# One attention-and-projection layer on eight cores: both output projections for one half of the tokens, then for the other

**Profiler page.** How to read it: one execution, slowest core, us unless ns; L and a number is a source line. 1 busy time by engine, 2 the same in 40 slices (tenths; PEclk the granted TensorE clock), 3 DMA queues, 4 the chain that set the end, 5 groups by cost and what they waited for, 6 DMA issues and landing times.

```text
span 3209.1 us, 51306 instructions; the slowest of 8 cores (3185.5 to 3209.1 us)
## 1 busy us (share of the span) xinstructions
PE 3027.0 (94%) x20314; PEld 1565.1 (49%) x20314; DVE 691.8 (22%) x944; ACT 1434.6 (45%) x1455; POOL 202.4 (6%) x393
## 2 busy tenths in 40 slices
PE   7999999999999899999999999999999986999993
PEld 2344444344444466666666666664444443444441
DVE  1111111556656100000000000001100463100033
ACT  2332331000000699999999999990000243000032
POOL 2000100000000100000000000000010000010100
PEclk9999999999999999999999999999999998999996
DMA  9733552244434742322222222305444797243389
GB/s 159 118 60 60 83 93 49 40 66 72 73 66 79 136 71 47 67 47 54 47 54 47 54 54 47 54 15 96 103 135 143 205 270 236 93 146 122 139 243 292
DMA packets 85566, 323.83 MB, mean 101 GB/s; under 512 B 12360, under 2 KB 17624, under 8 KB 79192
## 3 DMA queue, kind: packets, MB, share of 16 engines
q0 software_dynamic: 40400, 194.60, 32.4%
q1 hardware_dynamic: 44936, 125.95, 12.8%
HBM read 401.83 MB, written 113.25 MB: 161 GB/s over the span
## 4 chain that ended last, share of the span: by engine, by line
PE 79%; DMA 9%; ACT 5%; DVE 4%; issue 2%; POOL 0%; SPq 0%; DVEq 0%; ACTq 0%; POOLq 0%
PE ps L598 21%; PE ps L478 14%; PE ps L446 14%; PE ps L490 12%; PE ps L375 12%; ACT probs L955 5%; DMA xb<-x_tm 4%; DMA xb<-x1d 2%; DVE tm L759 1%; DMA X<-x_l 1%; DMA out<-yl 1%; PE ps L351 1%; PE ps L608 1%; PE ps L271 1%; PE ps L453 1%
## 5 line engine op out<-in xcount | busy, mean ns | idle before, releaser
L955 ACT ACTIVATE probs<-ps,negc 128x1024 bf16<-128x1024 f32 x1024 | 1040.9, 1114 | 48.2 <-PE ps L478 45.5
L598 PE MATMUL ps<-ring,QA 128*128 128x512 bf16 x4096 | 921.0, 381 | 0.9 <-DVE QA L746 0.9
L490 PEld LDWEIGHTS ps<-VA,probs 128*128 128x128 bf16 x8192 | 544.6, 97 | 299.3 <-issue 69.8
L490 PE MATMUL ps<-VA,probs 128*128 128x129 bf16 x8192 | 640.5, 220 | 38.8 <-DVE tm L759 38.7
L598 PEld LDWEIGHTS ps<-ring,QA 128*128 128x128 bf16 x4096 | 399.7, 98 | 479.0 <-issue 9.6
L478 PE MATMUL ps<-QA,KT 128*128 128x512 bf16 x2048 | 608.5, 378 | 8.5 <-ACT probs L955 3.6
L446 PE MATMUL ps<-X,WQ 128*128 128x512 bf16 x2048 | 449.9, 381 | 0.0
L975 ACT ACTIVATE cst<-ps 128x512 f32<-128x512 f32 x96 | 57.1, 598 | 604.8 <-PE ps L608 604.8
L446 PEld LDWEIGHTS ps<-X,WQ 128*128 128x128 bf16 x2048 | 199.6, 98 | 242.8 <-issue 7.1
L942 ACT ACTIVATE qsq<-QA 128x1024 bf16<-128x1024 bf16 x32 | 33.8, 1057 | 455.8 <-DVE QA L729 455.8
L683 DVE TENSOR_REDUCE red<-WQ 128x128 f32<-128x4096 bf16 x32 | 228.3, 7135 | 0.0
(11 more groups left out here) (142 smaller groups left out, 1169.6 us busy)
## 6 DMA issues: line engine op xcount, KB each, us to landing
ring<-wfd POOLq DMA_DIRECT2D x96, 512.0 KB, 9.3
X<-x_l POOLq DMA_DIRECT2D x64, 512.0 KB, 20.5
WQ<-wq_l POOLq DMA_DIRECT2D x32, 1024.0 KB, 10.0
wfd<-wf_l POOLq DMA_DIRECT2D x64, 512.0 KB, 6.3
ring<-wo_l POOLq DMA_DIRECT2D x32, 512.0 KB, 20.8
wfd<-wo_l POOLq DMA_DIRECT2D x32, 512.0 KB, 6.4
xb<-x_tm SPq DMA_DIRECT2D x32, 512.0 KB, 12.2
xb<-x1d SPq DMA_DIRECT2D x32, 512.0 KB, 11.5
```

The lines of the kernel that those rows point to most:

```text
L490: ins = pe.matmul(acc(ps, j), s["probs"][:, n % 4, j * 128:(j + 1) * 128], s["VA"][:, h // 8, kc, 0:129], start=(kc == 0 and j % 3 == 0), ...
L598: ins = pe.matmul(ps[:, bank, :], s["QA"][:, 4 * kg + kb, blk], s[f"ring{n % NR}"][:, kb, :], start=(kg == 0 and kb == 0), stop=False, ski ...
L955: sc.activation(s["probs"][:, n % 4, :], halves(ps, 2 * (n % 2)), AF.Exp, bias=s["negc"][:, n // 32:n // 32 + 1], scale=SCALE).then_inc(m[ ...
```

**Old kernel.**

| what | value |
|---|---|
| time, median of 3 runs | 3202.69 us (3200.03 to 3497.87) |
| the profiled execution's own time | 3210.68 us |
| its span, slowest core | 3209.1 us (cores 3185.5 to 3209.1) |
| mean granted clock of the cores | 0.982 to 0.986 |
| TensorE busy | 3027.0 us, 94% |
| ScalarE / VectorE busy | 1434.6 us, 45% / 691.8 us, 22% |
| HBM read / written | 401.83 MB / 113.25 MB |

**Reference program.**

```python
def _layernorm(x, axis=-1, eps=1e-5):
    m = jnp.mean(x, axis=axis, keepdims=True)
    v = jnp.var(x, axis=axis, keepdims=True)
    return (x - m) / jnp.sqrt(v + eps)

# x: [2, 4096, 4096] f32; 32 heads of 128, K and V of 4 heads
def attn(x, Wq, bq, Wk, bk, Wv, bv, Wo, bo):
    ...
    attn = jax.nn.softmax(scores, axis=-1)
    out = jnp.einsum('bghst,bhtd->bghsd', attn, V)
    ...
    return out @ Wo.T + bo

def ffn(h, W, b, A, B, gate_w, gate_b):
    out = h @ W.T + b
    # a softmax gate picks one rank r of (8, 16, 32, 64) for each token
    # and h @ A[:r].T @ B[:, :r].T is added
    ...

x = x + _layernorm(attn(_layernorm(x), ...))
x = x + _layernorm(ffn(_layernorm(x), ...))
```

**Patch.** The order of units becomes: w = 0 for blocks 0 to 3, w = 0 for blocks 4 to 7, w = 1 for blocks 0 to 3, w = 1 for blocks 4 to 7, 32 units each. Every weight tile is loaded twice, 256 loads in place of 128; of w = 0 the first 16 tiles come from f32 with a cast in each pass, and all others from the copy wfd, now 112 tiles. The norm of a block e (0 to 15, eight for each projection) is attached to unit `norm_from(e)` and works beside the next half's units, one block in four units; for the last four blocks it is one in two units. Where a norm's steps stand in each engine's program is now counted from that unit. Besides, the first two sums over WQ are taken in another order, and TensorE and VectorE wait for the constants only where they are first read.

```diff
-    t["wfd"] = nc.dram_tensor("wfd", [96, 128, 2048], BF16, kind="Internal").ap()
+    t["wfd"] = nc.dram_tensor("wfd", [112, 128, 2048], BF16, kind="Internal").ap()
...
 def unit(u):
-    w, r = divmod(u, 64)
-    if r < 48:
-        return w, r // 8, r % 8
-    return w, 6 + r % 2, (r - 48) // 2
+    half, r = divmod(u, 32)
+    if r < 24:
+        return half // 2, r // 4, 4 * (half % 2) + r % 4
+    return half // 2, 6 + r % 2, 4 * (half % 2) + (r - 24) // 2
+def tile_of(u, kg):
+    return 64 * (u // 32) + 8 * unit(u)[1] + kg
+def last_unit(e):
+    return 32 * (e // 4) + 25 + 2 * (e % 4)
+def norm_from(e):
+    return 32 * (e // 4) + 25 + (2 if e >= 12 else 4) * (e % 4)
+NORM_AT = {norm_from(e): e for e in range(16)}
...
-    sync_projection(q, t, s, m, 0)
-    sync_projection(q, t, s, m, 1)
+    q.wait_ge(m["pv"], 1024)
+    for i in range(3):
+        sync_load_x(q, t, s, m, i)
+    for u in range(128):
+        sync_unit(q, t, s, m, u)
+    for part in range(4):
+        sync_norm_part(q, t, s, m, 15, part)
...
+def sync_load_y(q, t, s, m, e, part):
+    k = e % 8
+    c = 24 * (e // 4) + 4 * (2 * part + 1) + k % 4
+    q.wait_ge(m[f"c_st{c % 2}"], 16 * (c // 2 + 1))
+    if e >= 2:
+        if e < 10:
+            q.wait_ge(m["xn"], 4 * (e - 2) + part + 1)
+        q.wait_ge(m[f"{'x1_st' if e < 10 else 'o_st'}{k % 2}"], 64 * (((e - 2) % 8) // 2 + 1))
+    q.dma_start(out=y_part(s, k, part), in_=t["y1d" if e < 8 else "y2d"][k, :, part_cols(part)]
+                ).then_inc(m[f"y_in{k % 2}{part}"], 16)
+def sync_load_x(q, t, s, m, i):
+    e, p = divmod(i, 4)
+    if e >= 8:
+        q.wait_ge(m[f"x1_st{e % 2}"], 64 * (e % 8 // 2 + 1))
+    q.dma_start(out=s[f"xb{i % 3}"], in_=t["x_tm" if e < 8 else "x1d"][e % 8, :, part_cols(p)]
+                ).then_inc(m[f"xs_in{i % 3}"], 16)
+def sync_norm_part(q, t, s, m, e, part):
+    i = 4 * e + part
+    q.wait_ge(m["add"] if e < 8 else m["fadd"], i % 32 + 1)
+    q.dma_start(out=t["x1d" if e < 8 else "out"][e % 8, :, part_cols(part)], in_=y_part(s, e % 8, part)
+                ).then_inc(m[f"{'x1_st' if e < 8 else 'o_st'}{e % 2}"], 16)
+    if i + 3 < 64:
+        sync_load_x(q, t, s, m, i + 3)
+    if e % 4 in (1, 2) and part < 3:
+        sync_load_y(q, t, s, m, e + 1, part)
...
+def sync_unit(q, t, s, m, u):
     w, j, tb = unit(u)
...
+    if j < 6:
+        c = store_of(u)
+        q.wait_ge(m["uev"], u + 1)
+        q.dma_start(out=t["y1d" if w == 0 else "y2d"][tb, :, j * 512:j * 512 + 512],
+                    in_=s["cst"][:, c % 2, :]).then_inc(m[f"c_st{c % 2}"], 16)
+    if u % 32 in (19, 20):
+        for part in range(2):
+            sync_load_y(q, t, s, m, 4 * (u // 32) + u % 32 - 19, part)
+    if u % 32 in (24, 25):
+        sync_load_y(q, t, s, m, 4 * (u // 32) + u % 32 - 24, 2)
...
+    for back in (1, 2):
+        if u - back in NORM_AT:
+            for part in (2 * back - 2, 2 * back - 1):
+                sync_norm_part(q, t, s, m, NORM_AT[u - back], part)
...
-    tensor_q_sum(pe, s, ps, m, 0)
     for n in range(HEADS):
         bank = 2 * (n % 2)
         pe.wait_ge(m[f"wq_in{n % 3}"], 16 * (n // 3 + 1))
...
             for c in range(2):
                 pe.matmul(ps[:, bank + c, :], s["WQ"][:, n % 3, kb, :], s["X"][:, c, kb, :],
                           start=(kb == 0), stop=False, skip_group_check=True)
-        if n + 1 < HEADS:
+        if n == 0:
+            tensor_q_sum(pe, s, ps, m, 0)
+        elif n + 1 < HEADS:
             tensor_q_sum(pe, s, ps, m, n + 1)
         pe.wait_ge(m["qws_ev"], n + 1)
         pe.wait_ge(m[f"bq_in{n % 4}"], 16 * (n // 4 + 1))
...
             ins = pe.matmul(ps[:, bank + c, :], s["WSQ"][:, n % 4, :], s["MS"][:, c, :],
                             start=False, stop=True, skip_group_check=True)
         ins.then_inc(m["q_acc"], 1)
+        if n == 0:
+            tensor_q_sum(pe, s, ps, m, 1)
...
+def tensor_between(pe, s, ps, m, u, kg):
+    for e in range(8):
+        at = 8 * (u - norm_from(e) - 3) + kg
+        if at in (6, 9, 12, 15):
+            tensor_turn_x(pe, s, ps, m, e, at // 3 - 2)
+        elif at == 17:
+            tensor_gate(pe, s, ps, m, e)
+        elif at == 28:
+            tensor_turn_u(pe, s, ps, m, e)
...
-        n = 64 * w + 8 * j + kg
-        if tb == 0:
+        n = tile_of(u, kg)
+        if tb % 4 == 0:
             pe.wait_ge(m[f"wt_in{n % NR}"], 16 * (n // NR + 1))
         if u == 0 and kg == 7:
             tensor_turn(pe, s, ps, m, HEADS - 1, 0)
...
         for kb in range(4):
             ins = pe.matmul(ps[:, bank, :], s["QA"][:, 4 * kg + kb, blk], s[f"ring{n % NR}"][:, kb, :],
                             start=(kg == 0 and kb == 0), stop=False, skip_group_check=True)
-        if tb == 7:
+        if tb % 4 == 3:
             ins.then_inc(m["tile"], 1)
-        tensor_between(pe, s, ps, m, 8 * (u - 48) + kg)
-    i = 8 * w + j
-    if tb == 0:
+        tensor_between(pe, s, ps, m, u, kg)
+    i = 8 * (u // 32) + j
+    if tb % 4 == 0:
         pe.wait_ge(m[f"bb_in{i % 2}"], 16 * (i // 2 + 1))
...
+    for u in range(128):
         vector_stats(v, s, m, u)
...
+        if u in NORM_AT:
+            e = NORM_AT[u]
+            if e < 8:
+                vector_first_norm(v, s, m, e)
+                vector_add_x(v, s, m, e, 0)
+                vector_add_x(v, s, m, e, 1)
+            else:
+                vector_last_norm(v, s, m, e - 8)
+                for part in range(4):
+                    vector_add_sum(v, s, m, e, part)
+        if u - 1 in NORM_AT and NORM_AT[u - 1] < 8:
+            vector_add_x(v, s, m, NORM_AT[u - 1], 2)
+            vector_add_x(v, s, m, NORM_AT[u - 1], 3)
+        if u - 2 in NORM_AT and NORM_AT[u - 2] < 8:
+            vector_second_norm(v, s, m, NORM_AT[u - 2])
+        if u - 5 in NORM_AT and NORM_AT[u - 5] < 8:
+            vector_gate(v, s, ps, m, NORM_AT[u - 5])
+        if u - 6 in NORM_AT and NORM_AT[u - 6] < 8:
+            vector_keep_u(v, s, ps, m, NORM_AT[u - 6])
...
+        if u in NORM_AT:
+            e = NORM_AT[u]
+            if e < 8:
+                scalar_root(sc, s, m, e, "mv", "sd", "agg", "root")
+            else:
+                scalar_last_norm(sc, s, m, e - 8)
+        if u - 2 in NORM_AT and NORM_AT[u - 2] < 8:
+            scalar_root(sc, s, m, NORM_AT[u - 2], "mv2", "sd2", "agg2", "root2")
+            scalar_normed(sc, s, ps, m, NORM_AT[u - 2])
...
-    for n in range(96):
-        g.wait_ge(m["score"], 10 * n + 16)
-        g.dma_start(out=t["wfd"][n], in_=t["wo_l"][n + 32] if n < 32 else t["wf_l"][n - 32]
+    for n in range(112):
+        g.wait_ge(m["score"], 9 * n + 16)
+        g.dma_start(out=t["wfd"][n], in_=t["wo_l"][n + 16] if n < 48 else t["wf_l"][n - 48]
                     ).then_inc(m["wf_c"], 16)
     g.wait_ge(m["score"], 1024)
     gpsimd_weights(g, t, s, m, 16)
     gpsimd_weights(g, t, s, m, 17)
     g.wait_ge(m["tr_mm"], 32)
     g.dma_start(out=s["GA"], in_=t["ga_l"].rearrange("p (a b) -> p a b", b=68)).then_inc(m["ga_in"], 16)
-    for n in range(18, 128):
+    for n in range(18, 256):
         g.wait_ge(m["tile"], n - 17)
         gpsimd_weights(g, t, s, m, n)
         if n % 8 == 7:
             i = n // 8
-            g.wait_ge(m["pacc"], 55 + i if i in (8, 9) else 64 * (i // 8) + 8 * (i % 8 - 1))
-            gpsimd_bias(g, t, s, m, n // 8)
+            a, j = divmod(i - 2, 8)
+            g.wait_ge(m["pacc"], 32 * a + (4 * j + 4 if j < 6 else j + 25))
+            gpsimd_bias(g, t, s, m, i)
 def gpsimd_weights(g, t, s, m, n):
-    if n == 32:
-        g.wait_ge(m["wf_c"], 16 * 96)
-    src = t["wo_l"][n] if n < 32 else t["wfd"][n - 32]
+    if n == 16:
+        g.wait_ge(m["wf_c"], 16 * 112)
+    r = n % 64
+    src = t["wo_l"][r] if n < 128 and r < 16 else t["wfd"][r - 16 if n < 128 else r + 48]
     g.dma_start(out=s[f"ring{n % NR}"], in_=src.rearrange("p (a b) -> p a b", b=512)
                 ).then_inc(m[f"wt_in{n % NR}"], 16)
```

More of the change, by code:

```diff
@@ L166, in store_of @@
 def store_of(u):
-    return 48 * (u // 64) + u % 64
+    return 24 * (u // 32) + u % 32
 def unit_out(s, u):
@@ L193, in sync_program @@
     q.dma_start(out=s["KT"][:, 2, :], in_=t["kd"][3]).then_inc(m["kt_in3"], 16)
-    sync_projection(q, t, s, m, 0)
-    sync_projection(q, t, s, m, 1)
+    q.wait_ge(m["pv"], 1024)
[5 more added lines that the diff above has]
+        sync_norm_part(q, t, s, m, 15, part)
     q.wait_ge(m["o_st0"], 256)
     q.wait_ge(m["o_st1"], 256)
-def sync_store_y(q, t, s, m, u):
-    w, j, tb = unit(u)
[L202 to L205, removed]
@@ L208, in sync_load_y @@
[L208 to L252, removed]
@@ L257, in tensor_program @@
 def tensor_program(pe, s, ps, m):
-    pe.wait_ge(m["const"], 80)
     pe.wait_ge(m["prep"], PREP)
     tensor_kv(pe, s, ps, m)
+    pe.wait_ge(m["const"], 80)
     tensor_q(pe, s, ps, m)
@@ L564, in tensor_turn_u @@
                  ).then_inc(m["um_tr"], 1)
[L567 to L574, removed]
 def tensor_unit(pe, s, ps, m, u):
@@ L629, in vector_program @@
```

(43 more changed lines are left out.)

**Estimate beforehand.** TensorE was taken to bound the projections, with the number of matmuls kept, so only idle time could be won: 3203 - 25 (middle norms) - 22 (tail) - 9 (first query head) = 3147 us, range 3120 to 3182.

**Outcome.** The edit cost 1.6% of the run time.

The kernel after takes 3256.18 us (median of four executions; 3202.99 before), a ratio of 1.0165 with a 95% interval of 1.0142 to 1.0189: slower by about 53 us.

A forecast was written before the change was run, and what follows sets the result against it.

The forecast's parts named there:

- The middle: Norms between the projections: of about 53 us of stall, 18 stay there and 10 at the second half's norms; 25 won.
- The tail: After the last matmul, where 53 us remained: four blocks start 43 us before that matmul, so 22 us are won.
- The query head: First query head: the 7.4 us wait for red and the slower clock behind it; reordered sums win 9 us.
- The wait for the constants at the start: Kernel start: starting earlier without the constants gives nothing, because x loads bind there.
- The way to slower: Cast tiles 66 to 79 come late; TensorE waits some 40 us at units 32, 36, again at 64, 96; about 3215 us.

**Why the prediction was wrong.**

The forecast was 3147 us, 56 below the kernel before, as the sum of three gains: 25 us at the norms in the middle, 22 at the end, 9 at the first query head. It came out at 3256, 53 above. The step that failed is the first, the stall that stays at the norms of w = 0; a further stall, at the norms in w = 1, was not in the sum at all.

**The main cause** is the doubled weight traffic beside the norms, which makes the norms' loads and the stores of evicted tiles land late. With each weight tile from the 18th on loaded by half, which leaves half of the weights out, the ring moved per unit what it had moved before the change, and the same program took 3201.2 us, 1.0009 of the kernel before (0.9998 to 1.002): the whole loss was gone. In the same units of w = 1 (93 to 110) the store of an eviction tile landed in 19.8 us in the median with full tiles and 7.9 with half, an x load in 23.3 and 14.7. Of the time beyond the matmuls, half tiles took off 21 us in units 27 to 43, 15 in units 43 to 80 and 22 in w = 1.

**The second cause** is VectorE's order. The gate of a block stands behind the next block's adds, the last of which waits for an x load that is issued only after the first add. TensorE comes to turn the gate's result eleven eighths of a unit after the gate's matmuls, some 10 us, and waited 100.6 us in six waits. With the gate moved ahead of the last two adds the kernel took 3226.2 us, 28 less. With that and half tiles it took 3162.8 us. Computing the gate earlier still, and turning its result two units later, removed the waits for it and won nothing more (3232.0 us): they came back as waits for the normed blocks and for ring tiles. That VectorE does not pass a stalled instruction is seen in the trace: the gate's input was ready at 2377.7 us and its first addition ran at 2399.9, right behind the late add. By the Trainium skill, "PSUM — Partial Sum Buffer", section "Engine vs sequencer instructions", the queues of ScalarE, VectorE and GpSimd are strict FIFO; the trace agrees.

**The middle** (the norms of w = 0) was the step that failed. It divided the megabytes between the first norm and the last block's transposes by 300 GB/s (171 for cast tiles), got 134 us against 116 us of matmuls, and left 28 us of stall over both halves. The bytes were about right: 35 MB were counted, and 188 us at 197 GB/s, the first of these stretches, are 37 MB. Two other things were wrong. First, the rate: the transfers are not one stream but chains of requests. An x part is requested when an earlier add is done, a cst tile can be written when its last store has landed, and a ring slot is filled when TensorE has left it. So the DMA engines were 0.81 busy and moved 197 GB/s there, while one request still took long: an x load issued among 13 requests for cast tiles took 16.4 us. Second, the sum priced no wait through an engine's program order. Call "excess" the time of a stretch of units beyond 7.127 us for each. Units 27 to 43 took 114 us of matmuls and 81 of excess, units 43 to 80 had 58 more. Less 25 us for transposes and gates, the stall that was forecast at 28 us was about 115, against some 51 before. Of it 102 us were TensorE's waits and 13 matmuls at a lower clock, which was 0.84 and 0.91 of full speed in the two stretches. With half tiles and the gate moved, the middle gained 11 us on the kernel before where 25 were forecast; so the step was too hopeful even at the weight traffic of before.

**The third group of norms**, of w = 1's blocks 0 to 3, is not in the sum. It cost 22 us: evictions waited 61.1 us for stores out of two-deep cst, TensorE waited for the evictions (10.3 us), for ring tiles and for the bias (4.6 us), and a unit's 32 matmuls took 8.75 us right after such a wait where 6.91 is their usual time; the granted clock was 0.94 in this stretch. SyncE, which issues these stores, also issues the norms' loads and stores, in the order of its program: between 2940 and 3115 us it waited 89.0 us for evictions, and the norms' next requests stand behind these waits in its program.

**The tail**, the time behind the last matmul, was right in mechanism and 8 us low. Four blocks instead of eight are left near the end; 23.1 us remain where 53.4 did, 30 won and 22 forecast.

**The query head** was right: the wait of 7.4 us for the sum over WQ is gone, and the projections start 8.1 us earlier, 9 forecast. (The wait stood at 577 to 585 us, in the 8th slice. The dip in the 14th slice is the start of attention, and it is there after the change too.) The wait for the constants at the start (14.0 us) became one for x loads (15.1 us), and gave nothing, as forecast.

**The way to slower** that the prediction named, with 3215 us, was cast tiles that come late to TensorE. TensorE itself waited for ring tiles only 3.7 us, none of them cast. With the cast taken out of the second pass the time was 3233.9 and 3242.4 us, so the cast is perhaps 12 to 20 us of the loss. In units 27 to 43 the excess fell from 81 to 60 us by this, as it did with half tiles; in the other two groups it fell by 6 us, and by some 37 with half tiles. The traffic did its harm to the norm's own loads and to the stores, not to the weights it was made of.

What stays open is how the cost splits between the bytes and the burst in which 14 tiles are requested during two units; spreading the burst was not tried. Nor was it tried whether the limit lies in a core's own DMA engines or in the memory that all cores load from. The two causes are not independent either: either one removed makes the other's price change (28 or 38 us for the order, 53 or 63 for the traffic).

**What to carry to other kernels.**

Before trading a second pass over weights for better overlap, look at what else is in flight there: here the loss came through the landing time of transfers of 256 and 512 KB with two or three buffers, at a mean of 197 GB/s where 302 had been reached, so dividing the bytes by the highest rate seen gave far too small a stall. When work is spread over more units, walk each in-order engine's program and ask, for every result that another engine waits for at a fixed place, which DMA stands ahead of it. With the norms of four blocks instead of eight at the end, the end became 30 us shorter. Whether this part pays alone was not tried: it needs the second pass over the weights of w = 1, beside which the third group of norms lost 22 us.

**What was unexpected.**

A 256 KB store took 2.0 us at its fastest and 32.3 at its slowest within the same kernel, with nothing changed but the other traffic. A bias tile of 65 KB took a median of 26.6 us between 2970 and 3110 us, as long as transfers eight times its size; it is issued by GpSimd, as the weight tiles are. A 512 KB tile with a cast from f32, whose source is twice as large, landed in 28.6 us in the median, one of bf16 in 10.1.
